# A state-space scan: the history products split between VectorE and GpSimd, with a second history buffer

### What does this kernel compute?

```python
x = L0_attn_x                                  # (16, 2048, 1024)
xn = _layernorm(x)
s = mamba_like_block(xn)                       # the recurrence below, then out_proj and a gated MLP
g = silu(int8_like_linear(xn))
return x + s * g

# inside the block: 16 heads, 64 channels a head (d), 48 states (s)
def step(h, inp):
    dt_t, b_t, c_t, u_t = inp
    a_bar = exp(dt_t[..., None] * A[None, :, None, :])
    h = a_bar * h + (dt_t * u_t)[..., None] * b_t[:, :, None, :]
    y_t = einsum('bhds,bhs->bhd', h, c_t)
    return (h, y_t)
```

### What does the change do?

The history gets two buffers, PF(22) and PF(24), taken in turn by tiles. The decay tile of `ti` = 0 is shared by both parities of chunk. The preparation of chunk k+1 is now called inside chunk k, after its first tile, instead of two chunks ahead after the last one. Of the four history products VectorE keeps the first, and in even tiles the second as well; the others go to GpSimd (`gtt`), two in even tiles and three in odd ones. The products no longer wait for one another, and each matmul waits for its own product only.

```diff
@@ -749,7 +749,13 @@
         m_exps = [None] * NCH
         m_rdt = [None] * NCH
         m_rdu = [None] * NCH
-        m_abuf = [[None] * NT, [None] * NT]
+        m_abuf = {}
+        m_abuf0 = [None]
+
+        def a_tile(Pp_, ti_):
+            if ti_ == 0:
+                return 0
+            return 2 * ti_ if Pp_ == 0 else 10 + 2 * ti_
         m_wfree = [None, None]
         m_wlast = [None, None]
         m_mfree = [None, None]
@@ -789,13 +795,13 @@
                          AP(s_rd, p_ * TC, [[2 * TC, 64], [1, TC]]),
                          True, True, waits=[mrdt_n[p_], m_pdt, mmx])
             m_repmm[k] = mmx
-            base_a = 0 if Pp == 0 else 14
             m_exp = []
             for ti in range(NT):
-                m_exp.append(act(PF(base_a + 2 * ti, 0, 2048), ps_mm.ap(),
+                m_exp.append(act(PF(a_tile(Pp, ti), 0, 2048), ps_mm.ap(),
                                  AF.Exp, scale=s_acol.ap()[:, ti:ti + 1],
                                  waits=[m_repmm[k], m_acol,
-                                        m_abuf[Pp][ti]]))
+                                        m_abuf0[0] if ti == 0
+                                        else m_abuf.get((Pp, ti))]))
             m_exps[k] = m_exp
             mmx = m_exp[-1]
             for d in range(DH_SUB):
@@ -810,16 +816,20 @@
             m_duev[k] = act(PB(24 + 2 * Pp, 0, 2048), ps_mm.ap(), AF.Copy,
                             waits=[m_dumm[k], m_wlast[Pp]])
 
-        def chunk_tiles(k):
+        h_free = [None, None]
+
+        def chunk_tiles(k, prep_next=None):
             dhg, tc_ = chunks[k]
             Pp = k % 2
-            base_a = 0 if Pp == 0 else 14
             du_i = 24 + 2 * Pp
             for ti in range(NT):
+                if ti == 1 and prep_next is not None:
+                    prep_next()
                 pp = ti % 2
-                a_i = base_a + 2 * ti
+                a_i = a_tile(Pp, ti)
                 w_i = 28 + pp * 2
                 m_i = 32 + pp * 2
+                h_i = 22 + 2 * (ti % 2)
                 a_seg = AP(pf, a_i * 1024, [[PF_N * 1024, 128],
                                             [TC, DH_SUB]])
                 w_seg = AP(pb, w_i * 1024, [[PB_N * 1024, 128],
@@ -843,30 +853,34 @@
                     m_t2 = vtt(w_seg, w_seg, s_tmp.ap(), ALU.add,
                                waits=[m_t1, m_w])
                     m_fx = vmemset(a_seg, 0.0, waits=[m_t2])
-                m_scan = vscan(PF(12, 0, 2048), PF(a_i, 0, 2048),
+                m_scan = vscan(PF(h_i, 0, 2048), PF(a_i, 0, 2048),
                                PB(w_i, 0, 2048),
-                               waits=[m_fx, m_w, scan_st["h"]])
-                m_abuf[Pp][ti] = m_scan
+                               waits=[m_fx, m_w, h_free[ti % 2]])
+                if ti == 0:
+                    m_abuf0[0] = m_scan
+                else:
+                    m_abuf[(Pp, ti)] = m_scan
                 m_wfree[pp] = m_scan
-                m_cw = vcopy(cs, AP(pf, 12 * 1024 + TC - 1,
+                m_cw = vcopy(cs, AP(pf, h_i * 1024 + TC - 1,
                                     [[PF_N * 1024, 128], [TC, DH_SUB]]),
                              waits=[m_scan])
                 m_carry[ti] = m_cw
                 ct_sl = AP(pb, 12 * 1024 + ti * L + tc_ * TC,
                            [[PB_N * 1024, 128], [1, TC]])
-                m_m = None
+                mqs = []
                 for d in range(DH_SUB):
-                    m_m = vtt(PB(m_i, d * TC, TC), PF(12, d * TC, TC),
-                              ct_sl, ALU.mult,
-                              waits=[m_scan, m_ct,
-                                     m_mfree[pp] if d == 0 else m_m])
-                scan_st["h"] = m_m
+                    on_v = d == 0 or (d == 1 and ti % 2 == 0)
+                    f_tt = vtt if on_v else gtt
+                    mqs.append(f_tt(PB(m_i, d * TC, TC),
+                                    PF(h_i, d * TC, TC), ct_sl, ALU.mult,
+                                    waits=[m_scan, m_ct, m_mfree[pp]]))
+                h_free[ti % 2] = mqs + [m_cw]
                 for qt in range(4):
                     pq, r0 = YQ[qt]
                     m_yq = mm(AP(pq, r0 * 512, [[512, 16], [1, 512]]),
                               s_yd.ap(), PB(m_i, qt * 512, 512),
                               start=(ti == 0), stop=(ti == NT - 1),
-                              waits=[m_m, m_yd,
+                              waits=[mqs[qt], m_yd,
                                      scan_st["yevl"] if ti == 0 else None],
                               skip=True)
                     m_mfree[pp] = m_yq
@@ -889,13 +903,11 @@
                             waits=[m_evs[qt]])
 
         chunk_prep(0)
-        chunk_prep(1)
         for k in range(NCH):
-            chunk_tiles(k)
-            if k + 2 < NCH:
-                chunk_prep(k + 2)
+            chunk_tiles(k, prep_next=(lambda kk=k + 1: chunk_prep(kk))
+                        if k + 1 < NCH else None)
         m_scan_done = [m_ydma[qt] for qt in range(4)]
-        m_hbuf = scan_st["h"]
+        m_hbuf = [x for x in h_free[0] + h_free[1] if x is not None]
 
         m_opTs = []
         for kt in range(8):
```

### What did one profiled run look like?

The page is one execution under the profiler, slowest core; times in us unless marked ns, Lnnn a source line. Parts: engine busy times, 40 slices in busy tenths (PEclk is TensorE's granted clock), DMA queues, the critical chain, the costliest instruction groups (busy, mean ns, idle before and its releaser), DMA issues.

```text
span 17119.8 us, 69429 instructions; the slowest of 8 cores (17098.6 to 17119.8 us)
## 1 busy us (share of the span) xinstructions
PE 4820.6 (28%) x11019; PEld 1000.6 (6%) x11019; DVE 9906.6 (58%) x8733; ACT 3185.7 (19%) x3440; POOL 3120.1 (18%) x772
## 2 busy tenths in 40 slices
PE   1123311111111111466553421111111111137555
PEld 0001000000000000011110100000000000001111
DVE  0023299999999998200002349999999999710011
ACT  0022312222122221100002332222222222100000
POOL 0000033333333332000000003333333333200000
DMA  2211100000000000200111110000000000020111
GB/s 56 65 41 37 50 3 4 4 4 4 4 3 4 4 4 10 63 29 24 41 44 42 34 47 4 4 4 4 4 3 4 4 4 4 20 69 16 33 41 41
DMA packets 354689, 376.18 MB, mean 22 GB/s; under 512 B 140024, under 2 KB 283608, under 8 KB 353248
## 3 DMA queue, kind: packets, MB, share of 16 engines
q1 hardware_dynamic: 354272, 371.75, 7.2%
HBM read 222.62 MB, written 148.91 MB: 22 GB/s over the span
## 4 chain that ended last, share of the span: by engine, by line
DVE 45%; DMA 20%; PE 17%; issue 11%; ACT 5%; SPq 2%; DVEq 1%; ACTq 0%; POOL 0%; POOLq 0%
DVE pb L230 24%; DVE pf L269 17%; PE ps_mm L280 14%; ACT pf L275 4%; DMA pb<-g_mid 2%; SPq L217 2%; DMA g_y<-s_yev 1%; PE ps_t L286 1%; DMA pf<-g_xn 1%; DMA g_xsc<-colA 1%; DMA s_rd<-g_dt 1%; DMA g_ct<-s_bc 1%; DMA g_bt<-s_bc 1%; DVE pf L230 1%; DMA pb<-g_xq 1%
## 5 line engine op out<-in xcount | busy, mean ns | idle before, releaser
L234 POOL TENSOR_TENSOR pb<-pb 128x2048 bf16<-128x2048 bf16 x768 | 3119.9, 4062 | 11733.7 <-DVE pf L269 6133.0
L230 DVE TENSOR_TENSOR pb<-pf,pb 128x512 bf16<-128x512 f32 x3072 | 4989.4, 1624 | 281.3 <-PE ps_r L280 31.9
L269 DVE TENSOR_TENSOR_SCAN pf<-pf,pb 128x2048 f32<-128x2048 f32 x768 | 3398.5, 4425 | 134.5 <-DVE pf L266 39.7
L280 PE MATMUL ps_mm<-pb 128*128 128x512 bf16 x4608 | 2616.2, 589 | 1161.3 <-DMA pb<-g_y 291.2
L280 PE MATMUL ps_y<-pb,s_yd 128*16 128x512 bf16 x1536 | 464.2, 597 | 5180.3 <-DVE s_tmp L230 3936.0
L275 ACT ACTIVATE pf<-ps_mm,s_acol 128x2048 f32<-128x2048 f32 x768 | 1441.2, 1975 | 1377.3 <-PE ps_mm L280 1377.3
L280 PE MATMUL ps_mm<-s_rd,s_pd 64*128 64x512 bf16 (+1 forms) x1024 | 593.5, 580 | 2982.0 <-ACT pf L275 1479.8
L230 DVE TENSOR_TENSOR pf<-pf 128x512 f32<-128x512 f32 (+1 forms) x288 | 216.4, 751 | 1967.2 <-ACT pf L275 1033.1
L275 ACT ACTIVATE s_yev<-ps_y 16x512 bf16<-16x512 f32 x256 | 150.5, 588 | 5701.5 <-PE ps_r L280 5698.4
L225 DVE CAST pb<-pf 128x512 bf16<-128x512 f32 (+3 forms) x427 | 206.4, 494 | 1726.0 <-DMA pf<-g_xsc 599.9
L230 DVE TENSOR_TENSOR pb<-pb 128x512 bf16<-128x512 bf16 x128 | 54.4, 425 | 1623.6 <-ACT pb L275 1623.6
(11 more groups left out here) (70 smaller groups left out, 2504.4 us busy)
## 6 DMA issues: line engine op xcount, KB each, us to landing
pf<-x SPq DMA_DIRECT2D x64, 512.0 KB
g_xn<-pf SPq DMA_DIRECT2D x64, 256.0 KB
g_dt<-pb SPq DMA_DIRECT2D x256, 64.0 KB
s_rd<-g_dt SPq DMA_DIRECT2D x256, 64.0 KB
pf<-g_xn SPq DMA_DIRECT2D x64, 256.0 KB
g_x<-pf SPq DMA_DIRECT2D x64, 256.0 KB
g_mid<-pb SPq DMA_DIRECT2D x128, 128.0 KB
pb<-g_mid SPq DMA_DIRECT2D x128, 128.0 KB
```

Of the source, the lines that this page charges most:

```text
L230: o.tensor_tensor(out=d, in0=x, in1=y, op=op), waits)
L234: o.tensor_tensor(out=d, in0=x, in1=y, op=op), waits)
L269: return S.op("v", lambda o, d=dst, a0=d0, a1=d1: o.tensor_tensor_scan(out=d, data0=a0, data1=a1, initial=0.0, op0=ALU.mult, op1=ALU.add), ...
L280: sp=stop, sk=skip: o.matmul(out=ot, lhsT=lh, rhs=rh, start=st, stop=sp, skip_group_check=sk), waits)
```

### What were the times without the change?

| | |
|---|---|
| time, median of 3 runs | 17121.83 us (17104.28 to 17130.72) |
| time of the profiled execution | 17121.33 us |
| its span on the slowest core | 17119.8 us |
| VectorE (DVE) busy | 9906.6 us, 58% |
| TensorE (PE) busy | 4820.6 us, 28% |
| ScalarE (ACT) busy | 3185.7 us, 19% |
| GpSimd (POOL) busy | 3120.1 us, 18%, 772 instructions |
| scan, VectorE | 3398.5 us, x768, 4425 ns each |
| history products, VectorE | 4989.4 us, x3072, 1624 ns each |
| `w` products, GpSimd | 3119.9 us, x768 |

### What was expected?

The prediction took each tile as a serial sum of VectorE and GpSimd work: 2.0 us off, 3.25 us on, net 1.25 us times 768 tiles, 960 us slower. It forecast 18,100 us, between 17,600 and 18,900 us.

### What happened to the run time?

Slower: a run takes 4.4% more time than it did.

The changed kernel takes 17,891.36 us (median of 8 runs, 17,886.51 to 17,906.0), against 17,123.48 us before, measured beside it. The ratio is 1.0444, interval 1.0428 to 1.046: 768 us slower. The profiled execution took 17,908.98 us.

What follows compares the result with a forecast made beforehand.

Steps and rivals of the forecast that it cites:

- the engines take turns: In the recurrence's tile, VectorE and GpSimd do not overlap in substance: scan 4.43 us, then products 6.92 us beside GpSimd's 4.04 us.
- The size of a moved product: On GpSimd, each moved history product was estimated at 1.3 us, so 2.5 of them add 3.25 us a tile.
- the moved products would come before the next tile's `w` in GpSimd's queue: In GpSimd's queue, moved products wait for the scan and precede the 4.04 us product the next scan needs; all 3.25 us count.
- The step that failed: On VectorE, taking off 2.5 of four history products at 0.79 us each was to remove 2.0 us a tile.
- the two history buffers and the later preparation neither help nor cost: Around the recurrence, the second buffer frees nothing and reordered preparation runs on ScalarE and TensorE, which have slack; no time assigned.
- The way to a faster kernel: In each tile, 1.5 VectorE products hide beside GpSimd's: 11.86 us a tile, about 16,810 us; chance of faster 0.07.

### Why the kernel got slower, and where the prediction was right

The main cause: an average of 2.5 of the four history products of each tile went from VectorE to GpSimd, and these two engines hardly work at the same time here. With all four products back on VectorE and the rest of the change kept, the kernel took 16,744 us; with the 2.5 on GpSimd it took 17,891 us. The move alone costs 1,147 us, or 1.51 us a tile in the recurrence, which has 768 tiles. Against it stands a gain of 380 us from another part of the change, the waits between neighbouring VectorE products that it drops, so that 768 us remain.

- That the engines take turns, so that a tile is a serial sum, was right. With nothing on GpSimd a VectorE product takes 687 ns in the mean; beside GpSimd's 4.05 us product it lasted 4.54 us. Taking GpSimd's product into VectorE as well brought the tile from 11.57 to 8.81 us. The Trainium skill, SBUF — State Buffer, section "SBUF: two separate sides", says that of a VectorE instruction with two inputs in SBUF and a GpSimd instruction that reads SBUF, the one that starts first gets the ports they share for its whole length while the other waits. The traces agree, and show it for the scan too: with `w`, GpSimd's u x B product, issued one tile earlier, a GpSimd product that started inside a scan took 5.08 us, and three of them beside that scan took 8.01 us, about the sum of both alone, 3 x 1.16 + 4.43 = 7.91 us.
- The size of a moved product was about right: 1.3 us was estimated from a quarter of GpSimd's 4,062 ns, and a product took 1.16 us undisturbed plus 0.13 us until the next started. The Trainium skill, GPSIMD Engine Reference, section "Performance versus the Vector engine", gives 4,497 ns for a float32 sum of 2,048 columns; a quarter of it, an estimate, is 1.12 us, near the 1.16 us of the trace.
- That the moved products would come before the next tile's `w` in GpSimd's queue, and so onto the way to the next scan, was right, and mattered more than the sum showed. The prediction called the product of the kernel before one "for the next tile"; it was made for the tile after next, and 2 of the 768 scans waited for it. After the change VectorE finishes its one or two products early and waits (6.87 us in one odd tile); meanwhile the handovers lie bare: 0.21 us from the scan's end to GpSimd's start, 0.13 us after each product, 0.58 us from `w` to the scan. With `w` issued ahead of the history products the tile fell from 13.08 to 12.03 us. So 1.06 of the 1.51 us hang on the queue's order, and the other 0.45 us is what 2.5 products on GpSimd cost even then.
- The step that failed is a term left out: the prediction priced a removed product at its distance from its neighbour before, 0.79 us, and went through the other parts of the change (history buffer, preparation, the matmuls' waits) without a word on the waits between the products. But 0.79 us held a wait of each product for its neighbour, and the change takes that wait out. The kernel before with only that wait removed took 16,758 us, 387 us less than the kernel before in the runs beside it (17,145 us): the distance fell to 0.60 us, three times a tile. So where +1.25 us a tile was predicted (2.0 us taken off VectorE, 3.25 us put on GpSimd), the runs show -0.60 us from the dropped wait and +1.51 us from the move, together +0.91 us. That the time still fell in the range is in part luck, since two errors offset each other: at 0.60 us a product the credit for 2.5 of them is 1.5 us and not 2.0 us, which by the prediction's own 3.25 us makes the move +1.75 us, and the gain of 0.60 us was left out.
- That the two history buffers and the later preparation neither help nor cost was right: the kernel with them and without the move took 16,744 us, the old layout with the wait removed 16,758 us, and both needed 11.57 us a tile.
- The way to a faster kernel that was named, VectorE's products hidden beside GpSimd's for 16,810 us, asked for an overlap that did not happen: GpSimd's first product took 1.72 us beside VectorE's and 1.16 us without.
- Open: 66 of the 768 us lie outside the recurrence, on the cores that end last; they lose most of the time between their two recurrences. The kernel before with only the wait removed shows such late cores as well (16,757 us beside 16,627 us), the kernel with nothing on GpSimd has one (14,605 us, the others at most 14,528 us), and the unchanged kernel had one in 4 of 15 executions, so neither GpSimd nor the new preparation is needed for them. Why the changed kernel had them every time, and what makes them late, was not tried.

### What carries over to other kernels?

Before work is moved from a busy VectorE to an idle GpSimd, look whether a VectorE instruction beside a GpSimd one lasts as long as the GpSimd one: then GpSimd's time is added and not hidden, and the exchange pays only where GpSimd is the faster of the two. Price every part of an edit, dropped waits too: run one part alone, since a gain (380 us here) can hide inside a loss. And where an engine executes in order, work placed ahead of what the next stage waits for is paid in full, and its handovers with it.

### What did the runs show of the hardware that was not expected?

- A wait of one VectorE product for the one just before it on the same engine costs 0.19 us: neighbours start 0.79 us apart with it and 0.60 us apart without.
- Length doesn't protect an instruction: a VectorE product of 128 x 4 took 4.00 us beside GpSimd, against 0.15 us alone, and a copy of 128 x 4 took 0.87 us against 0.17 us.
- Keeping both engines busy all the time bought almost no overlap: that tile took 12.03 us, and its parts alone (scan, VectorE's and GpSimd's history products, `w`) are 4.43 + 1.5 x 0.60 + 2.5 x 1.16 + 4.05 = 12.28 us; VectorE alone did all the work in 8.81 us (one run).
